# Twelve of a hundred input chunks worked during the histogram, and four input buffers in the ranking

## The chip, the cores and the metric

The kernel runs on one core of a Trainium2 chip. The metric is the device time of one launch in microseconds (us), the median of several runs; lower is better. The engines of a core are TensorE (PE, with its weight loads as PEld), VectorE (DVE), ScalarE (ACT), GpSimd (POOL) and SyncE (SP, which here only issues transfers). They share 16 DMA engines.

## The reference, cut to what matters

Four graph layers over 50,000 nodes of 256 features and 12,500 edges, with a residual and a layer norm after each. The edited stages serve the first layer and the sorting of the edges, which all four layers use:

```
h = (1.0 + eps[0]) * x + agg          # agg: weighted sum of neighbours' rows
h = bn_relu(h @ W1 + b1, g1, be1)     # batch norm over all 50,000 rows
```

The batch norm needs the mean and variance of `h @ W1` over all rows. The kernel gets them from the 256 x 256 matrix of products of h with itself (and its column sums), accumulated over all rows, to which the edges' contributions are added later. Apart from this, the edges have to be sorted by source and by destination node.

## The kernel before

The program is a sequence of phases, each ended by a barrier of all engines. The first ones are `setup` (loads, constants), `histogram`, `rank`, `segments` and `gin_edges`; layers two to four follow much later and aren't touched.

**`histogram`** counts the keys. The 12,500 edges are 100 tiles of 125; a key (source or destination node) is split into a high and a low digit. For each tile DVE writes four one-hot rows sets (two digits, two keys, 125 x 256 bf16, L318) into one of two buffers of `hot`, and PE multiplies the high digit's one-hots with the low digit's (four products, L353) and accumulates them in `acc`, a table of counts. The loop runs over pairs of tiles. PE waits for `s_hot` of the buffer, DVE for `s_used` of the buffer. SP meanwhile clears the part of the scratch tensor `XP` behind the node rows with one transfer of 125 partitions (L306). After the last tile DVE and PE turn the counts into offsets (L327 to L339).

**`rank`** gives each edge its place, tile by tile again, 100 tiles. ACT copies the running table (L436), the transposed one-hots (L449) and a rounded table (L442); PE transposes (`turn`, L532 and L533), looks up (`find`, L544) and counts the tile in (`count_in`, L553); DVE makes one-hots (L473), compares (L485), finds (L494), writes places and records (L503, L504) and the rest of the table (L510); POOL scatters each tile's records with two indirect transfers (L178). Interleaved with it, one of the 100 chunks of the input (500 rows, 125 partitions x 4 rows) goes with each tile: SP loads it into `xin` (two buffers; two transfers, of 112 and 13 partitions, `CUTS`), ACT scales it by 1 + eps into `xc` (two buffers, L456), SP stores it to `H`, the front part of `XP`, and PE multiplies it with itself into `gram` (`moments`, L564, 16 instructions). `gram` is seeded with zeros at L522.

The order on each engine is written out by `run_stages`, which at step t calls every piece for tile t minus its lag; four tiles are unrolled in a hardware loop. PE's order in the ranking is

```
run_stages(pe, [(1, turn), (3, find), (1, count_in), (1, moments)], T)
```

ACT's is `copy_table`, `copy_hot`, `round_table` (lag 1), `scale` (lag 0), DVE's `find`, `one_hot`, `places`, `same_before`, `table_rest` (lags 4, 0, 4, 1, 2), SP's `store` (lag 2), `load` (lag 0). Each engine works its queue strictly in that order.

Of the kernel before, what the change touches and what calls it, by code (L numbers as in the profile page):

```python
# [31 lines left out]
ACT = mybir.ActivationFunctionType  # L32
X = mybir.AxisListType.X

N, F, E = 50000, 256, 12500
P = 125
T = E // P
CH = 4 * P
NCH = N // CH
KH = F // 128  # L40
EPS = 1e-5
ALPHA = 0.2
H1, C1 = 4, 64
# [7 lines left out]
CUTS = ((0, 112), (112, 13))  # L51


class Use:
# [11 lines left out]
    ready = property(lambda self: self.value(1, 1))  # L66
# [9 lines left out]
class Chain:  # L76
# [5 lines left out]
    def step(self, ins):  # L82
        self.go(ins)
        self.done()
# [197 lines left out]

def histogram(nc, env):

    ph = Phase(nc, "hist")
    hot = ph.sb("hot", [P, 2, 2, 2, 256], BF16)
    count = ph.sb("count", [128, 2, 2, 256])
    incl = ph.sb("incl", [128, 2, 2, 256])  # L290
    tot = ph.sb("tot", [128, 4])
    ones = ph.sb("ones", [128, 256])
    full = ph.sb("full", [128, 128])
    offs = ph.sb("offs", [128, 4])
    acc = ph.ps("acc", [128, 2, 512])
    off = ph.ps("off", [128, 512])
    s_hot, s_used = ph.pair("hot"), ph.pair("used")
    s_v, s_all, s_tot, s_off, s_one = ph.sem("steps"), ph.sem("counted"), ph.sem("totals"), ph.sem("offsets"), ph.sem("ones")
    base = env["base"]
    s_clear = ph.sem("cleared")  # L300
    beyond = env["XP"].rearrange("n f -> (n f)")[N * F:N * FA].rearrange("(p k f) -> p k f", p=P, f=128)

    with nc.Block() as block:
        @block.sync
        def _(sp):
            sp.dma_start(beyond, env["zcol"][0:P, :].unsqueeze(1).broadcast_to([P, N * 8 // (P * 128), 128])).then_inc(s_clear, 16)  # L306
            sp.wait_ge(s_clear, 16)

        @block.vector
        def _(dve):  # L310
            dve.memset(ones[:, :], 1.0).then_inc(s_one, 1)
# [24 lines left out]
            dve.wait_ge(s_tot, 1)  # L336
            for key in range(2):
                for half in range(2):
                    ch.step(dve.tensor_scalar(base[:, key, half, :], base[:, key, half, :],  # L339
                                              offs[:, 2 * key + half:2 * key + half + 1], None, ALU.add))  # L340

        @block.tensor
        def _(pe):

            for key in range(2):
                pe.matmul(acc[:, key, :], env["ident_bf"][:, :], env["zrow"][:, :], start=True, stop=True)
            with pe.Fori(0, T // 2) as j:
                ready = pe.snap(4 * j + 4)
                for s in range(2):
                    pe.wait_ge(s_hot[s], ready)  # L350
                    for key in range(2):
                        for half in range(2):
                            mm = pe.matmul(acc[:, key, 256 * half:256 * half + 256],  # L353
                                           hot[:, s, 0, key, 128 * half:128 * half + 128], hot[:, s, 1, key, :],
                                           start=False, stop=True, skip_group_check=True)
                    mm.then_inc(s_used[s], 1)
# [12 lines left out]
            mm.then_inc(s_off, 1)  # L369
    ph.end()  # L370
# [3 lines left out]
def rank(nc, env, d):  # L374
# [5 lines left out]
    ph = Phase(nc, "rank")  # L380
# [9 lines left out]
    keyf = env["keyf"]  # L390
    upper = ph.sb("upper", [128, 128])
    s_upper, s_lower, s_high, s_low = ph.sem("upper"), ph.sem("lower"), ph.sem("table_rounded"), ph.sem("table_rest")
    xin = ph.sb("xin", [P, 2, 4, F])
    xc = ph.sb("xc", [P, 2, 4, F + 4])
    tab = ph.ps("tab", [128, 2, 512])
    look = ph.ps("look", [P, 2, 2, 256])
    rows = ph.ps("rows", [128, 4, 128])
    hT = ph.ps("hT", [128, 4, 2, 128], BF16)
    gram = env["gram"]
    s_x, s_h = ph.pair("x"), ph.pair("h_stored")  # L400
# [7 lines left out]
    with nc.Block() as block:  # L408
        @block.sync
        def _(sp):  # L410
            def load(at):
                s = at.slot(2)
                wait(sp, s_xc, at.count(1, -1))
                for a, n in CUTS:
                    sp.dma_start(xin[a:a + n, s, :, :], x_v[at.col, a:a + n, :, :].rearrange("o p j f -> (o p) j f")).then_inc(s_x[s], 16)

            def store(at):
                s = at.slot(2)
                sp.wait_ge(s_xc, at.count(1, 1))
                for a, n in CUTS:  # L420
                    sp.dma_start(h_v[at.col, a:a + n, :, :].rearrange("o p j f -> (o p) j f"), xc[a:a + n, s, :, 0:F]).then_inc(s_h[s], 16)
            run_stages(sp, [(2, store), (0, load)], NCH)
            for s in range(2):
                sp.wait_ge(s_h[s], 32 * (NCH // 2))

        @block.scalar
        def _(act):
# [21 lines left out]
                act.copy(hotT[:, s, :, :, :].rearrange("p k h n -> p (k h) n"), hT[:, :, 0, 0:P]).then_inc(s_hotT, 1)  # L449

            def scale(at):
                s = at.slot(2)
                act.wait_ge(s_x[s], at.uses(2, 32, 32))
                wait(act, s_h[s], at.uses(2, 32))
                wait(act, s_gr, at.count(1, -1))
                act.activation(xc[:, s, :, 0:F], xin[:, s, :, :], ACT.Copy, scale=env["onep"][0:P, :]).then_inc(s_xc, 1)  # L456
            run_stages(act, [(1, copy_table), (1, copy_hot), (1, round_table), (0, scale)], T)
            act.wait_ge(s_gr, T)
            act.copy(upper[:, :], gram[:, 0, 128:F]).then_inc(s_upper, 1)

        @block.vector
# [54 lines left out]
        def _(pe):  # L516
# [1 line left out]
                mm = pe.matmul(tab[:, key, :], env["ident"][:, :], env["base"][:, key, :, :].rearrange("p h n -> p (h n)"),  # L518
                               start=True, stop=True)
            mm.then_inc(s_seed, 1)  # L520
            for m in range(KH):
                pe.matmul(gram[:, m, 0:F + 1], env["zcol"][:, :], env["zwide"][:, 0:F + 1], start=True, stop=True)  # L522

            def turn(at):
                s = at.slot(RING)
                pe.wait_ge(s_hot, at.count(4, 4))
# [31 lines left out]
            def moments(at):  # L558
# [5 lines left out]
                        mm = pe.matmul(gram[:, m, 128 * m:F + 1], xc[:, s, j, 128 * m:128 * m + 128], xc[:, s, j, 128 * m:F + 1],  # L564
                                       start=False, stop=True, skip_group_check=True)
                mm.then_inc(s_gr, 1)
            run_stages(pe, [(1, turn), (3, find), (1, count_in), (1, moments)], T)

            pe.wait_ge(s_upper, 1)
            pe.matmul(gram[:, 1, 0:128], upper[:, :], env["ident"][:, :], start=False, stop=True, skip_group_check=True).then_inc(s_lower, 1)  # L570
# [321 lines left out]
def run_stages(eng, steps, total, tiles=100, unroll=RING, behind=4):  # L892
# [11 lines left out]
    for t in range(unroll * (tiles // unroll), total + most):  # L904
        for lag, step in steps:
            if 0 <= t - lag < total:
                step(At(0, unroll, t - lag))


def run_unrolled(eng, steps, total, ring=RING):  # L910
# [1469 lines left out]
def graph_net(nc, d):  # L2380

    with ExitStack() as ctx:
# [30 lines left out]
        with ExitStack() as early:  # L2413
            env["gram"] = early.enter_context(nc.psum_tensor("gram", [128, KH, 512], F32))
            with ExitStack() as sort:
# [5 lines left out]
                histogram(nc, env)  # L2421
                rank(nc, env, d)
            segments(nc, env)
            gin_edges(nc, env, d)
# [37 lines left out]
```

## Time and profile before

| | us |
|---|---|
| median of 3 runs (lowest, highest) | 4597.76 (4596.85, 4601.44) |
| the profiled execution, its time | 4595.28 |
| the profiled execution, its span | 4593.2 |
| histogram, tiles and products (39.7 to 127.8) | 88.1 |
| ranking, steps with a product (146.0 to 583.3) | 437.3 |

The span runs from the first to the last instruction of the profiled execution. All stamps below are microseconds from its start. A span of an instruction holds its latency, so instructions that follow each other overlap in the record; the distance of two starts is what one costs in a stream. The granted clock of PE (PEclk) is given as a share of 2.4 GHz; 0.50 is 1.2 GHz.

### The profile page before, as it was taken

What the parts mean: (1) busy time and instruction counts of PE and PEld (TensorE: products, weight loads), DVE (VectorE), ACT (ScalarE), POOL (GpSimd) and SP (SyncE); (2) the same over time, 40 slices, a digit from 0 to 9 for tenths busy, and PEclk for the clock granted to TensorE, in tenths of its full rate; (3) what the DMA queues carried; (4) which work ended last, traced back from release to release, by engine and by line L of the source; (5) the groups of instructions that cost most, each with busy time, mean ns of one, the idle gap of its engine ahead of it and who ended that gap; (6) DMA issues with size and microseconds to landing.
All of it is one profiled execution on the core that took longest, in us unless ns stands there. A gap on an engine that the chain in (4) does not pass through costs nothing. (4 is left out here: it accounts for less than half of the span.)

```text
span 4593.2 us, 91353 instructions
## 1 busy us (share of the span) xinstructions
PE 3488.3 (76%) x17524; PEld 2616.9 (57%) x17524; DVE 3319.8 (72%) x11837; ACT 2592.9 (56%) x6036; POOL 2942.8 (64%) x2825
## 2 busy tenths in 40 slices
PE   4899934446999997888888878777769958850587
PEld 2799922224888885555555645555558845530365
DVE  7788833334555567999999979888965577740798
ACT  0687712222666666777777748787854436640376
POOL 0366658885333335777777767888877836667476
PEclk9999955556999998998899877778889979985799
DMA  1688823333444447888888843333345537763344
GB/s 43 182 238 237 236 68 79 80 80 88 161 159 162 162 163 231 275 272 273 272 271 272 272 150 92 99 99 101 99 111 128 127 98 211 211 169 82 95 135 117
DMA packets 450182, 734.81 MB, mean 160 GB/s; under 512 B 171319, under 2 KB 284845, under 8 KB 450028
## 3 DMA queue, kind: packets, MB, share of 16 engines
q1 hardware_dynamic: 276204, 571.18, 40.5%
q0 software_dynamic: 173824, 162.17, 14.8%
q14 instruction: 129, 1.06, 0.1%
q8 instruction: 25, 0.41, 0.0%
HBM read 351.68 MB, written 389.16 MB: 161 GB/s over the span
## 5 line engine op out<-in xcount | busy, mean ns | idle before, releaser
L1222 PE MATMUL nodes_xp<-w_self,nodes_x3T 128*125 128x256 f32 x1600 | 493.6, 436 | 130.3 <-DVE nodes_elu L1333 123.5
L1080 POOL TENSOR_TENSOR mlp_r_parts<-mlp_r,mlp_r_parts 128x500 fp32r<-128x500 f32 x200 | 253.5, 1268 | 403.4 <-ACT mlp_r_parts L1066 394.2
L1371 POOL TENSOR_SCALAR nodes_x<-nodes_u,nodes_r,nodes_nm 125x256 f32<-125x256 f32 x800 | 459.8, 588 | 74.6 <-DVE nodes_nm L1326 67.8
L1222 PEld LDWEIGHTS nodes_xp<-w_self,nodes_x3T 128*125 128x125 f32 x1600 | 296.5, 206 | 208.7 <-issue 114.4
L774 PE MATMUL gram<-gin_both,gin_am 125*128 125x257 f32 x404 | 206.6, 667 | 266.2 <-DVE gin_both L757 254.0
L1379 POOL TENSOR_TENSOR nodes_v<-nodes_elu,nodes_x 125x512 f32<-125x512 f32 x200 | 253.7, 1269 | 176.6 <-DVE nodes_elu L1333 176.3
L1105 DVE BATCH_NORM_STATS2 mlp_stats<-mlp_y 128x500 f32 (+1 forms) x200 | 136.2, 681 | 255.6 <-ACT mlp_y L1056 255.6
L774 PEld LDWEIGHTS gram<-gin_both,gin_am 125*128 125x128 f32 x404 | 118.5, 323 | 354.2 <-issue 322.8
L178 POOL DMA_INDIRECT by_src<-rank_recs,rank_place x100 | 119.7, 1197 | 289.9 <-DVE rank_recs L504 289.3
L1019 PE MATMUL mlp_y<-mlp_hT,mlp_w 128*128 128x500 f32 x1200 | 296.7, 396 | 1.6 <-DVE mlp_hT L1099 0.9
L1019 PE MATMUL mlp_y<-mlp_r_parts,mlp_w 128*128 128x500 f32 x1200 | 287.4, 388 | 0.8 <-ACT mlp_y L1056 0.8
L564 PE MATMUL gram<-rank_xc 125*128 125x257 f32 (+1 forms) x1600 | 279.1, 328 | 0.0
L564 PEld LDWEIGHTS gram<-rank_xc 125*128 125x128 f32 x1600 | 249.3, 191 | 22.4
L1064 ACT ACTIVATE mlp_r<-mlp_y,affine 128x500 f32<-128x500 f32 x200 | 153.9, 769 | 180.9 <-PE mlp_y L1019 180.9
L727 DVE SCALAR_TENSOR_TENSOR gin_acc<-gin_acc,same,gin_msg 125x256 f32<-125x256 f32 x100 | 48.4, 484 | 286.3 <-ACT gin_msg L699 207.0
L1019 PEld LDWEIGHTS mlp_y<-mlp_r_parts,mlp_w 128*128 128x128 f32 x1200 | 225.2, 188 | 47.3 <-POOL mlp_r_parts L1080 1.1
L1019 PEld LDWEIGHTS mlp_y<-mlp_hT,mlp_w 128*128 128x128 f32 x1200 | 218.0, 188 | 41.3 <-DVE mlp_hT L1099 1.3
L1348 DVE TENSOR_SCALAR nodes_out<-nodes_v,nodes_mv,nodes_r 125x256 f32<-125x256 f32 x400 | 212.2, 570 | 32.1 <-ACTq L1277 30.7
L1235 ACT ACTIVATE nodes_z<-nodes_y,affine 128x250 f32<-128x250 f32 x400 | 215.3, 588 | 27.1 <-ACT nodes_r L784 18.1
L699 ACT ACTIVATE gin_msg<-gin_xd,srec 125x256 f32<-125x256 f32 x100 | 50.8, 508 | 309.0 <-DMA gin_xd<-x,other 309.0
L1255 ACT ACTIVATE nodes_x<-nodes_u,nodes_nm,nodes_r 125x256 f32<-125x256 f32 x400 | 219.1, 599 | 0.0
L178 POOL DMA_INDIRECT XP<-att_x_xp,write x101 | 122.7, 1215 | 86.9 <-ACT att_x_xp L2076 77.5
(406 smaller groups left out, 11561.4 us busy)
## 6 DMA issues: line engine op xcount, KB each, us to landing
X<-nodes_x SPq DMA_DIRECT2D x200, 448.0 KB
Y<-mlp_y SPq DMA_DIRECT2D x100, 500.0 KB
nodes_y<-Y SPq DMA_DIRECT2D x100, 500.0 KB
rank_xin<-x SPq DMA_DIRECT2D x100, 448.0 KB
XP<-rank_xc SPq DMA_DIRECT2D x100, 448.0 KB
mlp_h<-XP SPq DMA_DIRECT2D x100, 448.0 KB
nodes_x<-x SPq DMA_DIRECT2D x100, 448.0 KB
out<-nodes_out SPq DMA_DIRECT2D x100, 448.0 KB
```

The source lines that it names most:

```text
L178: self.pool.indirect_dma_start(table, bass.IndirectOffsetOnAxis(index, 0), rows, None, bounds_check=self.bound, oob_is_err=False).then_inc ...
L564: mm = pe.matmul(gram[:, m, 128 * m:F + 1], xc[:, s, j, 128 * m:128 * m + 128], xc[:, s, j, 128 * m:F + 1], start=False, stop=True, skip_g ...
L774: mm = pe.matmul(gram[:, m, 0:F + 1], am[:, s, 128 * m:128 * m + 128], both[:, s, 0:F + 1], start=False, stop=True, skip_group_check=True)
L1019: mm = pe.matmul(out[:, m, 0:CH], w[:, a, k, 128 * m:128 * m + 128], rows[:, s, b, k, :], start=((k, a, b) == terms[0]), stop=((k, a, b) = ...
L1064: act.activation(r[:, s, m, :], y1[:, m, 0:CH], ACT.Relu, bias=aff[:, 1, m:m + 1], scale=aff[:, 0, m:m + 1]).then_inc(s_r, 1)
L1080: pool.tensor_tensor(rp[:, s, 1, m, :], r[:, s, m, :], rp[:, s, 0, m, :], ALU.subtract).then_inc(s_rp, 1)
L1222: pe.matmul(xp[:, b, j, :], x3T[:, s, k, P * j:P * j + P], w_self[:, k, 0:F], start=(k == 0), stop=False)
L1235: act.activation(z[:, s, m, :], y[:, c, m, HC * h:HC * h + HC], ACT.Relu, bias=aff[:, 3, m:m + 1], scale=aff[:, 2, m:m + 1]).then_inc(s_z, 1)
L1255: act.activation(x3[:, at.slot(LONG), j, :], u[:, at.slot(LONG), j, :], ACT.Identity, bias=nm[:, s, 2, j:j + 1], scale=r[:, s, 2, j:j + 1] ...
L1348: dve.tensor_scalar(out[:, s, j, :], v[:, s, j, :], mv2[:, s, j, 0:1], r2[:, s, j:j + 1], ALU.subtract, ALU.mult).then_inc(s_out, 1)
L1371: pool.tensor_scalar(dst[:, s, j, :], u[:, at.slot(LONG), j, :], r[:, s, k, j:j + 1], nm[:, s, k, j:j + 1], ALU.mult, ALU.add).then_inc(do ...
L1379: pool.tensor_tensor(v[:, s, :, :], el[:, s, :, :], x3[:, at.slot(LONG), :, :], ALU.add).then_inc(s_v, 1)
```

## The change

Of the 100 chunks, the last twelve (88 to 99) are loaded, scaled, stored and multiplied during the histogram, one after every eight tiles; chunk c of these comes after tile 8c + 7. The histogram's input has four buffers (`RING`), its scaled chunk two. The clearing transfer stays first on SP. The seeding of `gram` moves to the head of the histogram. In `rank`, chunks 0 to 87 go with the first 88 tiles and the last twelve tiles have none; `xin` has four buffers, and SP's store has lag 4. PE and ACT of `rank` are written out by a new function, `run_two_parts`, which leaves out a piece from a given tile on.

```
+EARLY = 12
+REST = NCH - EARLY
 def histogram(nc, env, d):
+    xin, xc = ph.sb("xin", [P, RING, 4, F]), ph.sb("xc", [P, 2, 4, F + 4])
...
         def _(sp):
             sp.dma_start(beyond, ...).then_inc(s_clear, 16)
+            for c in range(EARLY + RING):
+                if c >= RING:
+                    sp.wait_ge(s_xc, c - RING + 1)
+                    for a, n in CUTS:
+                        sp.dma_start(h_v[REST + c - RING, a:a + n, :, :], xc[a:a + n, c % 2, :, 0:F]).then_inc(s_h[c % 2], 16)
+                if c < EARLY:
+                    for a, n in CUTS:
+                        sp.dma_start(xin[a:a + n, c % RING, :, :], x_v[REST + c, a:a + n, :, :]).then_inc(s_x[c % RING], 16)
+            for k in range(2):
+                sp.wait_ge(s_h[k], 32 * (EARLY // 2))
             sp.wait_ge(s_clear, 16)
+        def _(act):
+            act.preload_act_table_set("natural_log_exp_and_others")
+            for c in range(EARLY):
+                act.wait_ge(s_x[c % RING], 32 * (c // RING + 1))
+                if c >= 2:
+                    act.wait_ge(s_h[c % 2], 32 * (c // 2))
+                    act.wait_ge(s_gr, c - 1)
+                act.activation(xc[:, c % 2, :, 0:F], xin[:, c % RING, :, :], ACT.Copy, scale=env["onep"][0:P, :]).then_inc(s_xc, 1)
         def _(dve):
+            for k in range(2):
+                dve.memset(xc[:, k, :, F:F + 4], 1.0).then_inc(s_four, 1)
...
         def _(pe):
+            for m in range(KH):
+                pe.matmul(gram[:, m, 0:F + 1], env["zcol"][:, :], env["zwide"][:, 0:F + 1], start=True, stop=True)
+            def counted(first, last):
...
+            pe.wait_ge(s_four, 2)
+            for c in range(EARLY):
+                counted(4 * c, 4 * c + 4)
+                pe.wait_ge(s_xc, c + 1)
+                for j in range(4):
+                    for m in range(KH):
+                        mm = pe.matmul(gram[:, m, 128 * m:F + 1], xc[:, c % 2, j, 128 * m:128 * m + 128], xc[:, c % 2, j, 128 * m:F + 1],
+                                       start=False, stop=True, skip_group_check=True)
+                mm.then_inc(s_gr, 1)
+            counted(4 * EARLY, T // 2)
 def rank(nc, env, d):
-    xin = ph.sb("xin", [P, 2, 4, F])
+    xin = ph.sb("xin", [P, RING, 4, F])
-                s = at.slot(2)
-                wait(sp, s_xc, at.count(1, -1))
+                s = at.slot(RING)
+                wait(sp, s_xc, at.count(1, 1 - RING))
-            run_stages(sp, [(2, store), (0, load)], NCH)
+            run_stages(sp, [(4, store), (0, load)], REST, REST)
-            run_stages(act, [(1, copy_table), (1, copy_hot), (1, round_table), (0, scale)], T)
+            run_two_parts(act, [(1, copy_table, copy_table), (1, copy_hot, copy_hot), (1, round_table, round_table), (0, scale, None)],
+                          T, REST)
-            for m in range(KH):
-                pe.matmul(gram[:, m, 0:F + 1], env["zcol"][:, :], env["zwide"][:, 0:F + 1], start=True, stop=True)
-            run_stages(pe, [(1, turn), (3, find), (1, count_in), (1, moments)], T)
+            run_two_parts(pe, [(1, turn, turn), (3, find, find), (1, count_in, count_in), (1, moments, None)], T, REST)
+def run_two_parts(eng, steps, total, split, unroll=RING, behind=4):
+    most = max(lag for lag, _, _ in steps)
+    def alone(t):
+        for lag, early, late in steps:
+            step = early if t - lag < split else late
+            if 0 <= t - lag < total and step is not None:
+                step(At(0, unroll, t - lag))
...
...
```

## Rows read from the trace of the kernel before

**Rows 1.** Busy time by stage: stretch, its length, each engine, clock, DMA share.

```profile
core 0: us, PE busy (x) PEld busy (x) DVE busy (x) ACT busy (x) POOL busy (x), PEclk, DMA share, GB/s
...
39.70:127.80 88.10, 63.38 (x403) 31.67 (x403) 83.34 (x402) 0.00 (x0) 0.00 (x0) 1.00 0.06 18
...
146.00:583.30 437.30, 436.83 (x3378) 407.98 (x3376) 369.47 (x1671) 348.77 (x398) 260.74 (x195) 1.00 0.87 235
...
595.20:4593.20 3998.00, 2976.95 (x13699) 2169.21 (x13699) 2840.01 (x9676) 2240.14 (x5634) 2672.12 (x2609) 0.83 0.54 157
```

**Rows 2.** Timeline of PE in the ranking: start, length, engine, line, operation.

```profile
400.66 2.79 PE L564 MATMUL gram<-rank_xc 125*128 125x257 f32 x16
403.28 0.27 PE L532 MATMUL rank_hT<-ident_bf,rank_hot 125*128 125x125 bf16 x2
...
404.61 0.60 PE L553 MATMUL rank_tab<-rank_hot 125*128 125x256 bf16 x4
405.05 2.79 PE L564 MATMUL gram<-rank_xc 125*128 125x257 f32 x16
```

**Rows 3.** Timeline of DVE in the same stretch, idle time before in brackets.

```profile
404.21 0.35 DVE L485 SCALAR_TENSOR_TENSOR rank_junk<-rank_rows,keyf,before 125x125 f32<-125x125 f32 x1 [0.61 <-PE rank_rows L533]
...
408.32 0.35 DVE L485 SCALAR_TENSOR_TENSOR rank_junk<-rank_rows,keyf,before 125x125 f32<-125x125 f32 x1 [0.23 <-PE rank_rows L533]
```

**Rows 4.** Waits from 200 to 560 us: total, times, longest.

```profile
ACT rank_xc L456 <- DMA rank_xin<-x: 20.9, 31, 1.8
```

**Rows 5.** Timeline of all engines from 39 to 50 us.

```profile
39.66 0.98 SPq L306 DMA_DIRECT2D XP<-zcol  x1
...
44.57 5.54 DVE L318 TENSOR_SCALAR hist_hot<-iota_row,digit 125x256 bf16<-125x256 bf16 x25 [0.39 <-PE hist_acc L353]
...
48.10 0.61 PE L353 MATMUL hist_acc<-hist_hot 125*128 125x256 bf16 x4 [0.17 <-DVE hist_hot L318]
...
49.01 0.61 PE L353 MATMUL hist_acc<-hist_hot 125*128 125x256 bf16 x4 [0.30 <-DVE hist_hot L318]
```

**Rows 6.** Busy time in slices around the clearing transfer, columns as in rows 1.

```profile
41.00:56.00 15.00, 11.22 (x65) 5.63 (x66) 13.78 (x68) 0.00 (x0) 0.00 (x0) 1.00 0.35 105
56.00:57.00 1.00, 0.83 (x7) 0.51 (x6) 0.91 (x6) 0.00 (x0) 0.00 (x0) 1.00 0.11 31
57.00:58.00 1.00, 0.65 (x7) 0.31 (x4) 1.00 (x6) 0.00 (x0) 0.00 (x0) 1.00 0.01 4
```

**Rows 7.** Timeline of all engines from 126 to 152 us.

```profile
139.25 1.61 SPq L415 DMA_DIRECT2D rank_xin<-x  x4
...
142.84 1.73 PE L522 MATMUL gram<-zwide,zcol 128*128 128x257 f32 x4
...
143.53 1.15 ACT L456 ACTIVATE rank_xc<-rank_xin,onep 125x1024 f32<-125x1024 f32 x1 [3.00 <-DMA rank_xin<-x]
...
145.64 0.61 PE L553 MATMUL rank_tab<-rank_hot 125*128 125x256 bf16 x4 [0.62 <-ACT rank_table L436]
...
146.39 1.16 SPq L415 DMA_DIRECT2D rank_xin<-x  x2
...
151.85 1.15 ACT L456 ACTIVATE rank_xc<-rank_xin,onep 125x1024 f32<-125x1024 f32 x1 [0.97 <-DMA rank_xin<-x]
```

**Rows 8.** Busy time in slices after the histogram and at the ranking's start.

```profile
130.00:131.00 1.00, 0.00 (x0) 0.00 (x0) 0.93 (x3) 0.00 (x0) 0.00 (x0) 0.80 0.00 0
...
143.00:144.00 1.00, 1.00 (x4) 0.81 (x3) 0.00 (x0) 0.47 (x1) 0.00 (x0) 0.50 0.92 279
144.00:145.00 1.00, 1.00 (x8) 0.60 (x7) 0.00 (x0) 1.00 (x2) 0.00 (x0) 0.88 0.15 37
```

**Rows 9.** Timeline of POOL at the ranking's end.

```profile
578.44 1.19 POOL L178 DMA_INDIRECT by_src<-rank_recs,rank_place  x1 [0.30 <-DVE rank_recs L504]
...
586.25 1.20 POOL L178 DMA_INDIRECT by_src<-rank_recs,rank_place  x1 [0.30 <-issue]
...
589.24 1.19 POOL L178 DMA_INDIRECT by_src<-rank_recs,rank_place  x1 [0.30 <-issue]
```

More of the change, by code:

```diff
@@ L281, in setup, with histogram @@
     ph.end()
-def histogram(nc, env):
+def histogram(nc, env, d):
     ph = Phase(nc, "hist")
@@ L298, in histogram @@
     s_v, s_all, s_tot, s_off, s_one = ph.sem("steps"), ph.sem("counted"), ph.sem("totals"), ph.sem("offsets"), ph.sem("ones")
-    base = env["base"]
+    base, gram = env["base"], env["gram"]
+    xin, xc = ph.sb("xin", [P, RING, 4, F]), ph.sb("xc", [P, 2, 4, F + 4])
+    s_x, s_h = [ph.sem(f"x{k}") for k in range(RING)], ph.pair("h_stored")
+    s_xc, s_gr, s_four = ph.sem("xc"), ph.sem("gram"), ph.sem("ones_columns")
+    x_v = d["x"].rearrange("(c p j) f -> c p j f", p=P, j=4)
+    h_v = env["H"].rearrange("(c p j) f -> c p j f", p=P, j=4)
     s_clear = ph.sem("cleared")
@@ L306, in _ @@
             sp.dma_start(beyond, env["zcol"][0:P, :].unsqueeze(1).broadcast_to([P, N * 8 // (P * 128), 128])).then_inc(s_clear, 16)
-            sp.wait_ge(s_clear, 16)
+            for c in range(EARLY + RING):
[8 more added lines that the diff above has]
+                sp.wait_ge(s_h[k], 32 * (EARLY // 2))
+            sp.wait_ge(s_clear, 16)
+        @block.scalar
+        def _(act):
[6 more added lines that the diff above has]
+                act.activation(xc[:, c % 2, :, 0:F], xin[:, c % RING, :, :], ACT.Copy, scale=env["onep"][0:P, :]).then_inc(s_xc, 1)
         @block.vector
         def _(dve):
+            for k in range(2):
+                dve.memset(xc[:, k, :, F:F + 4], 1.0).then_inc(s_four, 1)
             dve.memset(ones[:, :], 1.0).then_inc(s_one, 1)
@@ L346, in _ @@
                 pe.matmul(acc[:, key, :], env["ident_bf"][:, :], env["zrow"][:, :], start=True, stop=True)
[L347 to L356, printed above, removed]
+            for m in range(KH):
+                pe.matmul(gram[:, m, 0:F + 1], env["zcol"][:, :], env["zwide"][:, 0:F + 1], start=True, stop=True)
+            def counted(first, last):
+                with pe.Fori(first, last) as j:
+                    ready = pe.snap(4 * j + 4)
+                    for s in range(2):
+                        pe.wait_ge(s_hot[s], ready)
+                        for key in range(2):
+                            for half in range(2):
+                                mm = pe.matmul(acc[:, key, 256 * half:256 * half + 256],
+                                               hot[:, s, 0, key, 128 * half:128 * half + 128], hot[:, s, 1, key, :],
+                                               start=False, stop=True, skip_group_check=True)
+                        mm.then_inc(s_used[s], 1)
+            pe.wait_ge(s_four, 2)
[5 more added lines that the diff above has]
+                        mm = pe.matmul(gram[:, m, 128 * m:F + 1], xc[:, c % 2, j, 128 * m:128 * m + 128], xc[:, c % 2, j, 128 * m:F + 1],
+                                       start=False, stop=True, skip_group_check=True)
+                mm.then_inc(s_gr, 1)
+            counted(4 * EARLY, T // 2)
             mm = pe.matmul(acc[:, 1, :], env["ident_bf"][:, :], env["zrow"][:, :], start=False, stop=True,
@@ L399, in rank @@
     gram = env["gram"]
-    s_x, s_h = ph.pair("x"), ph.pair("h_stored")
+    s_x, s_h = [ph.sem(f"x{k}") for k in range(RING)], ph.pair("h_stored")
     s_scat, s_scat2 = ([ph.sem(f"{n}{k}") for k in range(RING)] for n in ("scattered_a", "scattered_b"))
@@ L421, in store @@
                     sp.dma_start(h_v[at.col, a:a + n, :, :].rearrange("o p j f -> (o p) j f"), xc[a:a + n, s, :, 0:F]).then_inc(s_h[s], 16)
-            run_stages(sp, [(2, store), (0, load)], NCH)
+            run_stages(sp, [(4, store), (0, load)], REST, REST)
             for s in range(2):
-                sp.wait_ge(s_h[s], 32 * (NCH // 2))
+                sp.wait_ge(s_h[s], 32 * (REST // 2))
         @block.scalar
@@ L451, in scale @@
             def scale(at):
-                s = at.slot(2)
-                act.wait_ge(s_x[s], at.uses(2, 32, 32))
+                s, l = at.slot(2), at.slot(RING)
+                act.wait_ge(s_x[l], at.uses(RING, 32, 32))
                 wait(act, s_h[s], at.uses(2, 32))
                 wait(act, s_gr, at.count(1, -1))
-                act.activation(xc[:, s, :, 0:F], xin[:, s, :, :], ACT.Copy, scale=env["onep"][0:P, :]).then_inc(s_xc, 1)
-            run_stages(act, [(1, copy_table), (1, copy_hot), (1, round_table), (0, scale)], T)
-            act.wait_ge(s_gr, T)
+                act.activation(xc[:, s, :, 0:F], xin[:, l, :, :], ACT.Copy, scale=env["onep"][0:P, :]).then_inc(s_xc, 1)
+            run_two_parts(act, [(1, copy_table, copy_table), (1, copy_hot, copy_hot), (1, round_table, round_table), (0, scale, None)],
+                          T, REST)
+            act.wait_ge(s_gr, REST)
             act.copy(upper[:, :], gram[:, 0, 128:F]).then_inc(s_upper, 1)
@@ L907, in run_stages @@
                 step(At(0, unroll, t - lag))
+def run_two_parts(eng, steps, total, split, unroll=RING, behind=4):
[5 more added lines that the diff above has]
+                step(At(0, unroll, t - lag))
+    head = unroll * -(-(most + behind) // unroll)
+    middle, rest = unroll * (split // unroll), unroll * -(-(split + most) // unroll)
+    for t in range(head):
+        alone(t)
+    with eng.Fori(head // unroll, middle // unroll) as turn:
+        for a in range(unroll):
+            for lag, early, _ in steps:
+                early(At(turn, unroll, a - lag))
+    for t in range(middle, rest):
+        alone(t)
+    with eng.Fori(rest // unroll, total // unroll) as turn:
+        for a in range(unroll):
+            for lag, _, late in steps:
+                if late is not None:
+                    late(At(turn, unroll, a - lag))
+    for t in range(unroll * (total // unroll), total + most):
+        alone(t)
 def run_unrolled(eng, steps, total, ring=RING):
@@ L2420, in graph_net @@
                 setup(nc, env, d)
-                histogram(nc, env)
+                histogram(nc, env, d)
                 rank(nc, env, d)
```

## The prediction

> **What bounds the kernel now.** I read the busy time by stage first [rows 1]. The histogram takes 88.1 us, with VectorE (DVE) busy 83.34 of them and TensorE 63.38. The full part of the ranking stage takes 437.3 us, with TensorE busy 436.83, DVE 369.47, ScalarE (ACT) 348.77, GpSimd 260.74 and the DMA engines 0.87. The rest of the program, 3998 us, holds no edited line. So two stages matter, and they have different bounds: DVE builds one-hot rows without a gap in the first, TensorE has no gap in the second.
>
> The TensorE timeline of the ranking shows its step [rows 2]: the product of a chunk with itself starts at 400.66, the next piece (the transposes) at 403.28, the next chunk's product at 405.05. A step is 4.39 us, and the product is 2.62 us of it. DVE's timeline of the same steps [rows 3] goes from 404.21 to 408.32 with 0.23 us of waiting for TensorE ahead of the second: 3.88 us of work in a step. So DVE is the next bound, 0.51 us behind TensorE. ACT waits for input 20.9 us in 360 steady ones [rows 4], but TensorE has no gap there: that wait is covered.
>
> In the histogram [rows 5] 25 of DVE's instructions take 5.54 us, so four (one tile) take about 0.87. TensorE's four products of a tile show as 0.61 us, and 0.17 or 0.30 us of waiting stands between tiles. The drain of the last one is in the 0.61: in the ranking, groups of four of the same form follow each other at 0.44 us (0.60 shown; 404.61 to 405.05, [rows 2]). Thus 0.87 - 0.44 = 0.43 us of TensorE is free in each tile, 43 us over 100 tiles, and twelve products of 2.62 us are 31.4. By totals they fit; by buffers they don't.
>
> **The change: what a product costs the histogram.** The one-hot tile has two buffers, and that isn't changed. DVE can be two tiles ahead. Call the end of DVE's tile t zero, where t is the last tile before a product. TensorE starts t's products at 0.05, issues them until 0.49, then runs the chunk's product until 3.11, and the next tile's products until 3.72 (0.61 with drain). DVE ends tiles t+1 and t+2 at 1.74; tile t+3 needs the buffer of t+1, which comes free at 3.72 plus some 0.1. DVE stands still for 2.08 us. Afterwards TensorE has caught up within two tiles, since it needs 0.44 for what DVE makes in 0.87, and the same happens seven tiles later. So of each 2.62 us moved, 2.08 come back on the path of the histogram: 11 x 2.08 = 22.9 us for chunks 1 to 11. TensorE's queue is in order, so nothing of the next tile can pass the product.
>
> **The first chunk.** SyncE issues the clearing transfer (1.6 MB) first, at 39.66 [rows 5], and the input's loads behind it on the same queue. The clearing keeps 0.35 of the DMA engines busy at 105 GB/s from 41 to 56, 0.11 in the next microsecond and 0.01 in the one after [rows 6]. In the ranking the loads keep 0.87 of them busy at 235 GB/s [rows 1]. A flat 0.35 says that about five or six of sixteen engines carry it. A load over 112 partitions runs on all of them, and if an engine works its share of the queue off in order, the load's part on those engines waits for the clearing. The trace shows such a delay in small: the ranking's first load, on an empty queue, is issued at 139.25 and used at 143.53, 4.28 us; the one issued at 146.39 behind a store is used at 151.85, with ACT waiting, 5.46 us [rows 7]. The bounds for the first chunk's landing: not held up, 39.66 + 0.98 + 4.3 = 45; held up as a whole, 57.2 + 4.3 = 61.5. I take 59.5, nearer to the second by the flat 0.35 and the 5.46, and less than it because all but the held parts will have landed.
>
> The Trainium skill (DMA: Bandwidth & Descriptors, Why a DMA increments its semaphore by 16) says that a hardware-issued transfer uses the largest number of engines up to 16 that divides its slowest dimension, for 125 partitions five, and (Queues, rings and completion order) that each engine takes descriptors of one ring in order; the measured 0.35 agrees with the first, and no run here shows the second. By these rules the histogram grows by the 39.6 us below; if loads passed the clearing, by the 26.1 of rival 1.
>
> Then: scaling 1.15 us (143.53, [rows 7]) until 60.65. TensorE will have been idle since 49. After the histogram the granted clock goes from 1.00 [rows 1] to a mean of 0.80 in the slice 130 to 131, 2 to 3 us after the last product; it is 0.50 from 143 to 144 and returns between 144 and 145, five microseconds after TensorE took up work at 139.3 [rows 8]. So the first product runs at the low level of 1.2 GHz: two times 2.62, 5.2 us (the seeding products show 1.73 us for four there, [rows 7]). It ends at 65.9, the next tile's products at 66.5, DVE goes on at 66.6. DVE had ended its tenth tile at 44.57 + 24/25 x 5.54 = 49.9 [rows 5]. Stall: 16.7 us. The seeding of the second accumulator, now ahead of the first tile (1.7 us, TensorE in the way of the first one-hot tile), delays DVE by about 1.1 us, which disappears in this stall. Behind the waiting TensorE stand the one-hot products of all later tiles, and DVE waits for those; ACT and SyncE have nothing else in this stage. Later loads, stores and scalings have about 9 us for each chunk against 4.4 in the ranking, so they are hidden; the two extra memsets, the table load on idle ACT and the twelve small loops cost nothing that isn't under this cover (bound: 0.2 us each for the loops, 2 us).
>
> Histogram: 16.7 + 22.9 = +39.6 us.
>
> **The ranking.** Its start is set by ACT, which scales chunk 0 at 143.53 before it copies the table, and the first counting waits for the copy at 145.64 [rows 7]. Taking the seeding (142.84, 1.73 us) off TensorE therefore gains nothing there, and it leaves a gap ahead of 145.64 during which the clock may stay low: between 0 and 2.6 us (one product at 1.2 GHz) is lost; I take 1.3. Four buffers: the 88 steps with a product stay at TensorE's 4.39 us, so nothing. Store and load are issued in the same order and at the same events as before (a store as soon as its chunk is scaled), only the loads reach further ahead; ACT's 20.9 us of waiting shrink, uncovered gain 0 to 1 us, taken as 0.
>
> The last steps have no product. TensorE's share of a step is then 1.77 us, ACT's 348.77 / 99.6 - 1.15 = 2.35, GpSimd's two scatters 2 x 1.49 = 2.98 (two in the 2.99 from 586.25 to 589.24, [rows 9]), DVE's 3.88. From the step after chunk 87's product to the 96th tile's places, some 11 steps gain 4.39 - 3.88 = 0.51 each, 5.6 us. Behind that the last three tiles' scatters took 589.24 - 578.44 = 10.8 us [rows 9], stretched by the last product; at GpSimd's pace they take 8.94, a gain of 1.9. If the clock falls here TensorE needs 3.54 us of a 3.88 us step, still under DVE. Ranking: 1.3 - 5.6 - 1.9 = -6.2 us. Bounds: no gain at all, to 7.5 and no clock loss.
>
> **Sum.** 39.6 - 6.2 = +33.4 us. The profiled execution took 4595.28 us for a span of 4593.2, 2.1 around it; so 4628.7 for one like it. It lies 2.5 below the median of the runs shown, 4597.76, against which I state the forecast: 4631.2 us.
>
> **Rivals.**
> 1. The loads aren't held up by the clearing. Chunk 0 is ready at 45 + 1.15, before tile 7 ends. Then 12 x 2.08 + 1.1 (seeding) = 26.1, less 6.2: +19.9, 4617.7 us. For it: ten or eleven engines are free, and the trace never shows two transfers of one queue overtaking. Against: the flat 0.35. Chance 0.17.
> 2. TensorE's clock doesn't come back in the histogram after the idle stretch. A chunk period is then 8 tiles x 0.87 of TensorE and 5.2: 12.1 us against 6.9; 12 x 5.2 = 62, with 13 for the first wait, less 6: about +69, 4667 us. Against: the clock stood at 1.00 through the whole histogram on less TensorE work. Chance 0.05.
> 3. The other side, faster: the moved work is free. The histogram's idle TensorE time takes in the products without a stall, and the ranking's last steps fall to the next bound but one, GpSimd's 2.98: 12 x 1.41 + 1.9 = 18.8 us gained, 4579 us. It decides from a stall under 0.8 us a chunk (12 x 0.8 = 9.6 of 18.8, leaving 9.2). Against: two one-hot buffers hold 1.74 us, TensorE is away for 2.62 + 0.44, and DVE's 3.88 has no wait left in it but 0.15. Chance 0.02. With the histogram free and the last steps at DVE's pace it is 4597.8 - 6.2 = 4592, no change; a stall of up to 1.3 us a chunk with no first wait also ends inside the bound. Chance 0.05.
>
> **How the numbers follow.** The forecast has 0.70, and 0.01 is left for anything else. Its own range: landing 57.5 to 61.5 (-2, +2), clock at the start of the ranking (-1.3, +1.3), loops +2, last steps (-1.3, +6.2): 4627 to 4642. The range with the first rival below, and with both late bounds above: 4615 to 4643. About 0.2% (9.2 us) is what a measurement of this kernel can tell from no change. Faster 0.02, same 0.06, slower 0.92.
>
> **What the profile after would show.** DVE waits for the histogram's products about 2.1 us, eleven times, and once some 17 us, with ACT's first scaling waiting for the input until about 59.5; the histogram ends near 167. A granted clock near 0.5 in the fifties and low sixties. TensorE at 4.39 us a step through 88 steps of the ranking, then steps of 3.9 with DVE gapless. Wrong would be: a first scaling before 50 (rival 1), DVE stalls that differ from 2.1 (my buffer count), the clock low after 70 (rival 2), last steps still at 4.4 (a wait that I don't see).

## The result, and the profile after

The changed kernel takes 4634.44 us (median of 4 runs, 4630.76 to 4643.78) against 4598.89 for the one before (4 runs): ratio 1.0084, 95% interval 1.0067 to 1.0100. The change makes the kernel slower, by 36 us by the medians and 39 by the ratio; 33.4 us were forecast. The profiled execution took 4632.98 us with a span of 4631.3, 38.1 more than the one before.

DVE's timeline of the histogram, changed kernel:

```profile
40.43 1.46 DVE L347 TENSOR_SCALAR hist_hot<-iota_row,digit 125x256 bf16<-125x256 bf16 x7 [0.27 <-issue]
42.87 6.95 DVE L347 TENSOR_SCALAR hist_hot<-iota_row,digit 125x256 bf16<-125x256 bf16 x32 [0.97 <-PE hist_acc L386]
66.51 6.93 DVE L347 TENSOR_SCALAR hist_hot<-iota_row,digit 125x256 bf16<-125x256 bf16 x32 [16.70 <-PE hist_acc L386]
75.58 6.93 DVE L347 TENSOR_SCALAR hist_hot<-iota_row,digit 125x256 bf16<-125x256 bf16 x32 [2.14 <-PE hist_acc L386]
84.65 6.93 DVE L347 TENSOR_SCALAR hist_hot<-iota_row,digit 125x256 bf16<-125x256 bf16 x32 [2.14 <-PE hist_acc L386]
...
166.39 1.71 DVE L347 TENSOR_SCALAR hist_hot<-iota_row,digit 125x256 bf16<-125x256 bf16 x8 [2.14 <-PE hist_acc L386]
```

DVE, gapless from 44.57 on in [rows 5], now stands still once for 16.70 us and then after every eight tiles for 2.14 (once 2.25), in all 40.35 us, each time for TensorE's `hist_acc`: TensorE hasn't yet read the one-hot buffer that DVE has to write next. ACT's and SyncE's timelines show what came ahead of the long stall:

```profile
58.90 1.15 ACT L334 ACTIVATE hist_xc<-hist_xin,onep 125x1024 f32<-125x1024 f32 x1 [18.17 <-DMA hist_xin<-x]
```

```profile
39.43 0.99 SPq L313 DMA_DIRECT2D XP<-zcol  x1
...
40.47 13.24 SPq L321 DMA_DIRECT2D hist_xin<-x  x1
```

The second row of SyncE is one instruction, the first chunk's load of 112 partitions. SyncE took 13.24 us to hand it over, until 53.71. TensorE's timeline and the slices of busy time there (columns as in [rows 1]):

```profile
60.10 5.51 PE L397 MATMUL gram<-hist_xc 125*128 125x257 f32 x16 [11.36 <-ACT hist_xc L334]
65.40 1.39 PE L386 MATMUL hist_acc<-hist_hot 125*128 125x256 bf16 x8
```

```profile
41.00:54.00 13.00, 5.82 (x35) 3.14 (x34) 7.74 (x37) 0.00 (x0) 0.00 (x0) 0.94 0.36 107
54.00:55.00 1.00, 0.00 (x0) 0.00 (x0) 0.00 (x0) 0.00 (x0) 0.00 (x0) 0.50 0.71 203
55.00:56.00 1.00, 0.00 (x0) 0.00 (x0) 0.00 (x0) 0.00 (x0) 0.00 (x0) 0.50 1.12 373
```

Until 54 the DMA engines are as busy as in [rows 6], 0.36 at 107 GB/s: nothing but the clearing runs. The 2,530 packets from 42 to 54 are of 512 B on average, as the clearing's are. TensorE has nothing to do from 48.74 on. Its clock has fallen to 0.50, and the first product lasts 5.30 us (60.10 to 65.40) instead of 2.62.

GpSimd's timeline of the ranking's end:

```profile
566.82 1.19 POOL L180 DMA_INDIRECT by_src<-rank_recs,rank_place  x1 [1.36 <-DVE rank_recs L549]
...
571.32 1.19 POOL L180 DMA_INDIRECT by_src<-rank_recs,rank_place  x1 [1.37 <-DVE rank_recs L549]
...
587.26 1.19 POOL L180 DMA_INDIRECT by_src<-rank_recs,rank_place  x1 [1.23 <-DVE rank_recs L549]
...
591.17 1.19 POOL L180 DMA_INDIRECT by_src<-rank_recs,rank_place  x1 [1.23 <-DVE rank_recs L549]
...
613.69 2.07 POOL L180 DMA_INDIRECT by_src<-rank_recs,rank_place  x1 [0.30 <-DVE rank_recs L549]
...
624.16 1.19 POOL L180 DMA_INDIRECT by_src<-rank_recs,rank_place  x1 [0.30 <-issue]
```

One of the last tiles with a product took 4.50 us (566.82 to 571.32; the mean of all is 4.39), one without takes 3.91 (587.26 to 591.17). Measured from one stage's first load to the next's, the two profiles give:

| | before | changed | difference |
|---|---|---|---|
| start to the ranking's first load | 139.25 | 180.28 | +41.0 |
| ranking | 456.0 | 449.9 | -6.1 |
| segments and first layer's edges | 513.6 | 517.4 | +3.8 |
| rest | 3484.3 | 3483.7 | -0.6 |
| span | 4593.2 | 4631.3 | +38.1 |

Below, "histogram +x" is the first row's difference from 139.25, and "ranking" the second row.

### The profile page after: what moved, and what is told of

It is laid out like the page before. It is cut to its first block and busy times, and to the rows that moved or that the text cites. A ratio compares the mean times of both kernels' runs of the same rounds, so it can differ in the third digit from the quotient of the medians.

```text
span 4631.3 us, 91389 instructions
## 1 busy us (share of the span) xinstructions
PE 3491.4 (75%) x17523; PEld 2629.3 (57%) x17524; DVE 3326.8 (72%) x11839; ACT 2593.9 (56%) x6037; POOL 2949.5 (64%) x2825
## 5 line engine op out<-in xcount | busy, mean ns | idle before, releaser
L606 PE MATMUL gram<-rank_xc 125*128 125x257 f32 (+1 forms) x1408 | 245.6, 328 | 0.0
L1418 DVE TENSOR_SCALAR nodes_out<-nodes_v,nodes_mv,nodes_r 125x256 f32<-125x256 f32 x400 | 212.7, 571 | 32.0 <-ACTq L1347 30.6
L606 PEld LDWEIGHTS gram<-rank_xc 125*128 125x128 f32 x1408 | 219.3, 191 | 19.7
L180 POOL DMA_INDIRECT out<-att_fin,write x101 | 125.3, 1240 | 84.0 <-DMA att_fin<-G 55.7
```

Source lines behind the costliest of these rows:

```text
L180: self.pool.indirect_dma_start(table, bass.IndirectOffsetOnAxis(index, 0), rows, None, bounds_check=self.bound, oob_is_err=False).then_inc ...
L1418: dve.tensor_scalar(out[:, s, j, :], v[:, s, j, :], mv2[:, s, j, 0:1], r2[:, s, j:j + 1], ALU.subtract, ALU.mult).then_inc(s_out, 1)
```

## The experiments

**The clearing behind the first loads.** The clearing transfer is issued behind the first four chunks' loads.

```
-            sp.dma_start(beyond, ...).then_inc(s_clear, 16)
             for c in range(EARLY + RING):
+                if c == RING:
+                    sp.dma_start(beyond, ...).then_inc(s_clear, 16)
```

> The clearing transfer is issued behind the first four loads. My theory (the first load was held up by the clearing on the engines that carry it): ACT's first scaling starts near 45 instead of 58.9, and only the stalls of 2.1 us per product stay, twelve of them: the histogram is 26 to 27 us longer than before the change instead of 41, the kernel +20 to +21 us (ratio 1.0045). Rival (the first load is late for another reason, such as four chunks of loads at once): the first scaling stays near 59 and the kernel near +35 (1.008).

Measured: ratio 1.0049 (1.0031 to 1.0067), 4619.18 us. The ranking's first load is at 165.90, so the histogram is 26.7 us longer than before, as expected. ACT's timeline:

```profile
43.15 1.15 ACT L335 ACTIVATE hist_xc<-hist_xin,onep 125x1024 f32<-125x1024 f32 x1 [2.75 <-DMA hist_xin<-x]
46.12 1.15 ACT L335 ACTIVATE hist_xc<-hist_xin,onep 125x1024 f32<-125x1024 f32 x1 [1.82 <-DMA hist_xin<-x]
65.58 1.15 ACT L335 ACTIVATE hist_xc<-hist_xin,onep 125x1024 f32<-125x1024 f32 x1 [18.32 <-DMA XP<-hist_xc]
```

The first scaling is at 43.15 and the long stall is gone; the short ones, now twelve of 2.14 to 2.24, stay. But the third scaling now waits 18.32 us for the first store, whose two transfers SyncE took 17.62 us to issue. So the clearing held up the store behind it as it had held up the load. Here nothing on the path needed it yet: the third scaling ended at 66.73 and TensorE began that product at 66.79.

**Four one-hot buffers in the histogram.** DVE and TensorE loop over four tiles instead of two.

```
-    hot = ph.sb("hot", [P, 2, 2, 2, 256], BF16)
+    hot = ph.sb("hot", [P, RING, 2, 2, 256], BF16)
-                counted(4 * c, 4 * c + 4)
+                counted(2 * c, 2 * c + 2)
```

> Four one-hot buffers in the histogram instead of two, the clearing still first. My theory (a product costs what TensorE is away beyond the tiles that DVE can be ahead): a stall per product of 3.8 - 4 x 0.87 = 0.3 to 0.4 us instead of 2.14, eleven times, and the first wait about 15 us instead of 16.7: histogram +20 us, kernel +14 (1.003). Rival (the stall is TensorE's time or contention, not the number of buffers): 2.1 us per product as now, kernel +35 (1.008).

Measured: ratio 1.0031 (1.0021 to 1.0040), 4612.08 us; histogram +17.3.

```profile
65.17 6.41 DVE L347 TENSOR_SCALAR hist_hot<-iota_row,digit 125x256 bf16<-125x256 bf16 x32 [15.88 <-PE hist_acc L386]
72.32 6.41 DVE L347 TENSOR_SCALAR hist_hot<-iota_row,digit 125x256 bf16<-125x256 bf16 x32 [0.75 <-PE hist_acc L386]
79.48 6.41 DVE L347 TENSOR_SCALAR hist_hot<-iota_row,digit 125x256 bf16<-125x256 bf16 x32 [0.75 <-PE hist_acc L386]
```

The stall falls from 2.14 to 0.75 with TensorE's work unchanged, as the theory of the buffers says and the rival doesn't. It is 0.75 and not 0.35. DVE is also quicker in this loop, 0.80 us a tile instead of 0.87, and so 0.26 us further ahead after four tiles; the other 0.14 us I can't account for. That the kernel came out at the 14 us expected is partly luck: the stalls cost 4.4 us more than computed, and DVE's quicker pace, which the expectation didn't have, gave back some 6.5 over 100 tiles.

**The product in pieces.** After each tile TensorE does one or two of a product's eight pairs of instructions; the hardware loop is written out.

```
+            for t in range(T):
...
+                due = 0 if t < 7 else len(pieces) * (t - 6) // (T - 7)
+                for c, j, m in pieces[done:due]:
+                    if j + m == 0:
+                        pe.wait_ge(s_xc, c + 1)
+                    mm = pe.matmul(gram[:, m, 128 * m:F + 1], ...)
```

> TensorE does one eighth of a product (one or, now and then, two pairs of instructions, 0.21 or 0.43 us) after each tile from the eighth on, two one-hot buffers, the clearing still first. My theory: TensorE is away less than DVE is ahead, so no stall but the first, which is shorter by most of a product at the low clock: DVE goes on near 62 instead of 66.5, then loses some 2 us until the clock is back; histogram +15, kernel +9 (1.002). Rival (TensorE's time counts as such): 2 us per chunk stay in some form, kernel +30 or more.

Measured: ratio 1.0032 (1.0019 to 1.0046), 4612.24 us; histogram +16.8. DVE's timeline:

```profile
62.44 0.92 DVE L347 TENSOR_SCALAR hist_hot<-iota_row,digit 125x256 bf16<-125x256 bf16 x4 [11.88 <-PE hist_acc L387]
...
65.43 24.50 DVE L347 TENSOR_SCALAR hist_hot<-iota_row,digit 125x256 bf16<-125x256 bf16 x112 [0.84 <-PE hist_acc L387]
90.11 53.15 DVE L347 TENSOR_SCALAR hist_hot<-iota_row,digit 125x256 bf16<-125x256 bf16 x240 [0.17 <-PE hist_acc L387]
```

The long wait is 11.88 us, then come 0.36 (not shown) and 0.84, after that nothing over 0.17. The stalls of the later products are gone with two buffers and the same TensorE work. The kernel is 14 to 15 us over before where I had 9: the histogram and the ranking together are +10.5 in the profile, and 3.6 lie behind the ranking (see the second profiles below).

**Both: pieces, and the clearing behind the first loads.**

> Both: pieces, and the clearing behind the first loads. My theory: neither kind of stall is left, the histogram is 0 to 2 us longer than before the change, the ranking 6 us shorter: the kernel 4 to 6 us faster than before (0.999). Rival (the two costs aren't independent, or the pieces slow DVE): histogram +5 or more, kernel not faster than before.

Measured: ratio 1.0015 (1.0005 to 1.0025), 4604.87 us; histogram +8.9 where 0 to 2 were expected. This expectation failed. DVE and ACT:

```profile
69.29 0.92 DVE L348 TENSOR_SCALAR hist_hot<-iota_row,digit 125x256 bf16<-125x256 bf16 x4 [5.01 <-PE hist_acc L388]
```

```profile
65.95 1.15 ACT L335 ACTIVATE hist_xc<-hist_xin,onep 125x1024 f32<-125x1024 f32 x1 [18.25 <-DMA XP<-hist_xc]
```

The held first store, which cost nothing in the run with the clearing behind the first loads, is bare once the other stalls are gone. The third chunk comes too late: TensorE waits 3.94 us for its scaling, works on at a granted clock of 0.50 from 68 to 70, and DVE waits 5.01 us.

**The clearing in two parts, still first.**

```
-            sp.dma_start(beyond, ...).then_inc(s_clear, 16)
+            for a, n in CUTS:
+                sp.dma_start(beyond[a:a + n], ...).then_inc(s_clear, 16)
```

> The changed kernel with the clearing still first, but cut into two transfers of 112 and 13 partitions as the loads are. My theory (the one of 125 partitions runs on about a third of the engines, and the loads wait on those): the clearing takes 5 to 8 us instead of 15, the first scaling is at 48 to 51 instead of 58.9, the histogram 29 to 31 us longer than before the change, the kernel +23 to +26 us (1.0055). Rival (the clearing is bound by its 512 B packets, not by the engines that it uses): first scaling still near 59, kernel +35.

Measured: ratio 1.0057 (1.0042 to 1.0073), 4624.36 us; histogram +32.5, a little over the 29 to 31 expected. The first scaling is at 50.91 and DVE's first stall 8.03 us instead of 16.70. The slice while only the clearing runs:

```profile
41.00:43.00 2.00, 2.00 (x9) 1.30 (x8) 0.75 (x4) 0.00 (x0) 0.00 (x0) 1.00 0.99 257
```

The DMA engines are busy at 0.99 and move 257 GB/s, against 0.36 and 107: cut as the loads are, the same bytes use all the engines, and it isn't the size of the packets that held the one transfer back.

**The clearing from ScalarE's queue.** This was made to tell apart why the loads come late.

```
         def _(act):
+            act.dma_start(beyond, ...).then_inc(s_clear, 16)
```

> The changed kernel with the clearing issued by ScalarE on its own queue, and SyncE's loads at the start of the stage. In the changed kernel SyncE's first load instruction lasted 13.2 us behind the clearing, and no transfer but the clearing ran until 54. Theory A (the issuing queue is blocked: SyncE can't hand over a load before most of the clearing's packets are out, whichever engines are free): here the loads start at once, the first scaling is at 44 to 48 and the histogram 26 to 28 us longer than before the change, kernel +21 (1.0045). Theory B (the loads wait on the five engines that carry the clearing, as the prediction put it): the free engines' parts run early, but the load is whole only when those engines are free, first scaling at 55 or later, kernel +30 or more.

Measured: ratio 1.0053 (1.0036 to 1.0070), 4622.16 us; histogram +26.5. The timelines of SyncE and ACT, and the slices:

```profile
39.06 3.92 SPq L320 DMA_DIRECT2D hist_xin<-x  x8
```

```profile
39.07 1.42 ACTq L327 DMA_DIRECT2D XP<-zcol  x1
...
44.56 1.15 ACT L334 ACTIVATE hist_xc<-hist_xin,onep 125x1024 f32<-125x1024 f32 x1 [2.75 <-DMA hist_xin<-x]
```

```profile
42.00:48.00 6.00, 4.59 (x28) 2.29 (x25) 5.04 (x24) 2.24 (x2) 0.00 (x0) 1.00 1.03 290
```

Theory A's numbers came. All eight loads are issued in 3.92 us, the DMA engines are full from 42 on, and the first scaling is at 44.56, though the clearing is in flight with the same shape; packets of ScalarE's queue still run after 75 us. So the engines that carry the clearing don't keep a load away by being busy with it. On a queue of its own the clearing has also lost its place ahead of the loads in each engine's order, so this run alone doesn't exclude the order in which an engine works off one queue, as the prediction had it. The changed kernel's trace does, for the 13.24 us: the load's issuing instruction hadn't ended, and no packet of it ran on the engines that were free. Why the issue stands still behind the clearing no run here shows.

**The histogram without its products** (the sums over the last twelve chunks are missing; loads, scalings and stores stay, but a scaling no longer waits for a product).

> The changed kernel without the twelve products in the histogram; the clearing, the loads, the scalings and the stores stay, and the ranking has its 88 products (so the sums over the last twelve chunks are missing). My theory (the products cost the stalls, the transfers and scalings are hidden): no stall in the histogram, it is 0.5 to 1 us longer than before the change, the ranking 6 us shorter, the kernel 5 us faster than before (0.9988). Rival (the transfers and scalings slow DVE or TensorE as well): histogram +5 us or more.

Measured: ratio 0.9987 (0.9978 to 0.9997), 4595.44 us; histogram +2.1 (0.5 to 1 were expected; the stage began 0.5 us later than before), ranking -5.9. DVE's timeline:

```profile
43.87 85.32 DVE L347 TENSOR_SCALAR hist_hot<-iota_row,digit 125x256 bf16<-125x256 bf16 x392 [1.27 <-PE hist_acc L386]
```

No gap in 98 tiles: transfers and scalings are hidden. Of the 41 us all but 2 come in only where TensorE has the products to do; the late first load too costs time only because a product waits for it.

**Four input buffers alone**, in the ranking of the kernel before.

> The kernel before with the four input buffers of the ranking alone (the load's and store's lags as in the change). My theory (TensorE bounds the steps, ACT's waits for the input are covered): ACT's waits for the input in the ranking fall from 30.6 us to under 5, the time stays within 2 us of before (1.000). Rival (the deeper queue of loads delays stores and scatters, or the waits did cost something): slower or faster by 3 us or more.

Measured: ratio 0.9999 (0.9989 to 1.0008), 4595.30 us. ACT waited for the input 43 times, 30.6 us in all, in the ranking of the kernel before; of that only the wait for the first chunk is left, 3.0 us. Its waits for TensorE's transposes rose instead:

```profile
ACT rank_hotT L449 <- PE rank_rows L533: 89.2, 98, 1.3
```

They were 57.6 before. The wait moved, and the ranking took 455.2 us against 456.0.

**Twice the rest of the table in the last twelve tiles.** DVE writes it into a spare tile first.

```
+                dve.tensor_tensor(spare[:, :], table[:, b, ...], table_bf[:, s, 0, ...], ALU.subtract).then_inc(s_extra, 1)
+                table_rest(at)
```

> The changed kernel; in the ranking's last twelve tiles DVE does the 1.2 us rest of the table twice (once into a spare tile). My theory (DVE sets the last steps at 3.9 us): their step becomes 3.9 + 1.15 = 5.05 us, the ranking 12 to 14 us longer than in the changed kernel, the kernel +47 to +50 us over before (1.0105). Rival (GpSimd's scatters or a chain through ACT set 3.9 us and DVE has slack): less than 5 us more than the changed kernel.

Measured: ratio 1.0106 (1.0086 to 1.0126), 4645.72 us. The ranking took 461.1 us, 11.2 more than in the changed kernel; GpSimd's scatters now follow every 5.0 to 5.2 until 620.87:

```profile
610.82 1.19 POOL L180 DMA_INDIRECT by_src<-rank_recs,rank_place  x1 [1.37 <-DVE rank_recs L550]
...
615.84 1.19 POOL L180 DMA_INDIRECT by_src<-rank_recs,rank_place  x1 [1.46 <-DVE rank_recs L550]
```

1.13 us more on DVE is 1.1 us more a step: DVE sets the last steps. The sum is 11.2 and not 12 to 14: the last scatters of the drain follow each other at GpSimd's pace, 2.99 us from 632.15 to 635.14, whatever DVE does, and cover a part.

**Pieces, and the clearing last.** The clearing, in two parts, is issued behind the last store. This was the version that the earlier runs pointed to.

> Products in pieces after the tiles, and the clearing, in two transfers, behind the last store. My theory (the 5 us stall left in the version with pieces and the clearing behind the first loads came from the first store, now queued behind the clearing): no stall over 0.5 us is left, histogram +2 to +3, ranking -6.1: the kernel 2 to 4 us faster than before, which is under what the measurement tells (0.9993). Rival (stores and loads among the one-hots cost DVE or TensorE time of themselves): +5 us or more stay.

Measured: ratio 1.0000 (0.9991 to 1.0009), 4598.83 us, no difference from before. Histogram +3.5 (+2 to +3 expected), ranking -6.0. DVE has no stall over 0.5 us behind its first tiles; it takes 53.14 us for 60 tiles, 0.886 each:

```profile
76.74 53.14 DVE L348 TENSOR_SCALAR hist_hot<-iota_row,digit 125x256 bf16<-125x256 bf16 x240 [0.17 <-PE hist_acc L388]
```

Before the change it was 0.87; 0.02 us over 100 tiles is 2 of the 3.5 us. So even with both costs removed the change isn't worth a measurable gain: it can only win the 6 us between TensorE's and DVE's step in twelve tiles, and the histogram takes 3.5 of them back.

**Second profiles of both kernels**, for the 3.8 us behind the ranking.

> The kernel before, unchanged, for a second profile. From the segments' first load to the first load of the dense layers it took 513.6 us, and 515.9 to 517.4 in the five profiles of the changed kernel and its variants. If that is the spread of single executions, this one may lie anywhere from 512 to 518; if the change costs 2 to 4 us behind the ranking, it stays at 513 to 514.

> The changed kernel once more, for a second profile. From the segments' first load to the dense layers' first load the kernel before took 513.6, 515.1 and (with four input buffers) 514.6 us, the changed kernel and its variants 515.9 to 517.4 in six profiles. If the change costs about 2 us there this one is at 516 to 518; if it was chance, anywhere from 513.

Each is one execution. Measured: 515.1 us for the kernel before (4593.63 us in all), 518.2 for the changed one (4633.18 us). With the run above with ScalarE's clearing, 514.8, the changed kernel and its variants lie between 514.8 and 518.2 (eleven profiles, mean 516.6), before and its variant with four input buffers at 513.6 to 515.1 (three, mean 514.4). They overlap, so some 2 us may be there, and I have no cause for them.

The second profile of the changed kernel also tells how far one profile's stages can be trusted. TensorE's timeline there, and DVE's long stall:

```profile
59.88 4.45 PE L397 MATMUL gram<-hist_xc 125*128 125x257 f32 x16 [11.11 <-ACT hist_xc L334]
...
185.48 4.46 PE L606 MATMUL gram<-rank_xc 125*128 125x257 f32 x16
```

```profile
64.92 6.93 DVE L347 TENSOR_SCALAR hist_hot<-iota_row,digit 125x256 bf16<-125x256 bf16 x32 [15.07 <-PE hist_acc L386]
```

The histogram's first product took 4.29 us (59.88 to 64.17) instead of 5.30, since the clock came back while it ran; the stall is 15.07 us and the histogram +39.5, not +41.0. The ranking's first product took 4.30 us instead of 2.62, and the ranking 451.7 us, not 449.9. The eleven short stalls are the same, ten of 2.14 and one of 2.24.

## Why the prediction was right, point by point

- **TensorE's absence against two buffers: right.** Forecast 2.08 us for each of eleven products; measured ten times 2.14 and once 2.25, 23.7 us against 22.9. With the TensorE work unchanged four buffers cut it to 0.75 and pieces take it away.
- **The first chunk: right size, wrong mechanism.** DVE went on at 66.51 where I had 66.6. "The load's part on those engines waits for the clearing" failed: nothing of the load ran on the free engines, because SyncE couldn't issue it until 53.7. It landed by 58.90, 5.2 us after that. That my 59.5 fits is luck: it came from bounds that a wrong picture happened to bracket. The product began 0.55 us earlier than computed, and it and the next tile's products, at the low clock, took 0.5 longer. The two rules of the Trainium skill that I had weighed (DMA: Bandwidth & Descriptors) aren't contradicted. The clearing alone at 0.36, and in two parts at 0.99, agrees with the first (Why a DMA increments its semaphore by 16), by which the size of a transfer's slowest dimension sets how many engines it uses. The second (Queues, rings and completion order), the order in an engine's ring, is what I had put the hold on, and it was not what held for the first 13 us. With the clearing on another queue the load was used at 44.56, inside the clearing's time.
- **The first product at half the clock: right** in the first profile, 5.30 us against 5.2. In the second it took 4.29, and the stall was 1.6 us shorter.
- **The ranking's start: the 1.3 us weren't lost in this profile.** The first product began 6.5 us after the first load (6.8 before) and took 2.62. In the second profile of the changed kernel it took 4.30 (185.48 to 189.78): the granted clock was 1.00 from 183 to 185, while TensorE waited 2.01 us for the copied table, and 0.50 from 186 to 189. The run with four one-hot buffers shows the same, 3.83 us after a wait of 2.61; the other twelve profiles have 2.62 or 2.63. So the bounds of 0 and 2.6 were right, and most of these executions lost nothing.
- **Four buffers worth nothing: right** (0.9999).
- **The last steps: right.** 3.91 us against 3.88, and DVE as the bound, shown by the doubled rest. TensorE's granted clock did fall there, to a mean of 0.73 from 600 to 612, and as forecast the step kept DVE's length. The scatters of the last three tiles went from 10.8 to 10.5 us, not to 8.9: one scatter of 2.07 us and one of 1.79 stand among them. With the start the ranking is -6.1 against -6.2. That is luck: the start cost 1.3 us less than forecast, the end gave 1.6 less, and the two cancel.
- **Rivals.** 1 (loads not held) didn't occur; undoing the hold gave what it named, 1.0049 to 1.0053, 21 to 25 us by the medians for the 20 computed. 2 (the clock stays low): it was back at 0.97 in the slice from 66 to 68. 3 (moved work is free): with pieces and the clearing last the work is nearly free (+3.5 us), but the last steps stay at DVE's pace, so the outcome is "no change", as its second half said.
- **The sum.** The histogram is 41.0 against 39.6 us, the ranking -6.1 against -6.2. Behind the ranking, where the prediction had nothing, the profiles differ by 3.2 us, of which some 2 may be the change's, with no cause shown. The forecast's own range adds up to 4643 at its upper end, not 4642; the measured 4634.44 lies inside either way.

## What to carry to other kernels

When work is moved into another engine's idle time, compare how long the receiving engine is away at a stretch with how long its partner's buffers last (2.62 us against 1.74 here), not the totals. Where it is away longer, cut the work into pieces or add buffers; here the two came out alike (4612.24 and 4612.08 us). What the move gains is the distance to the next bound of the stage it leaves (0.48 us a step), not the work itself (2.62). And a big transfer that uses few of the DMA engines, put first in a queue, delayed the load or the store right behind it by over 13 us, though engines were free. It was harmless as the last of its queue, did less harm cut as the loads are, and little to the loads from another queue (first scaling at 44.56).

## What the runs showed of the hardware that I had not expected

- A load behind the clearing kept SyncE's issuing instruction for 13.24 us, with the DMA engines at 0.36, and a store behind it the two issuing instructions for 17.62 us; the same clearing on ScalarE's queue let eight loads go in 3.92 us.
- DVE's one-hots run at 0.80 us a tile when four tiles are unrolled into four buffers, 0.87 with two, and 0.886 against a TensorE stream that is written out with pieces. I didn't find out why.
- The same first product of the ranking, in the same kernel, took 2.62 us in one execution and 4.30 in another. In the second TensorE's granted clock rose to 1.00 by 183, TensorE waited 2.01 us, and the clock was back at 0.50 from 186 on.
